# A graph layer on one core: a small memset on GpSimd behind each indirect gather

## The edit

A tile `pacer` of 128x2 is added, and a semaphore `paced`. Behind each gather of logits and each gather of values GpSimd sets this tile to zero, and before each of these memsets but the first it waits until the one before has ended. Nothing reads the tile.

```diff
+        pacer = sb("pacer", [128, 2])
...
+            paces = [0]
+
+            def pace():
+                if paces[0]:
+                    eng.wait_ge(S["paced"], paces[0])
+                eng.memset(pacer[:, :], 0.0).then_inc(S["paced"], 1)
+                paces[0] += 1
+
             def gather_logits(k):
...
                         eng.indirect_dma_start(out=ELP[:, g, c, :], out_offset=None, in_=el_tab[:, :],
                                                in_offset=bass.IndirectOffsetOnAxis(ap=src_i[:, t:t + 1], axis=0)).then_inc(logits_in[k % 2], 16)
+                        pace()
...
                     eng.indirect_dma_start(out=ring[:, slot, :], out_offset=None, in_=val_tab[:, :],
                                            in_offset=bass.IndirectOffsetOnAxis(ap=src_i[:, 2 * u + s:2 * u + s + 1], axis=0))\
                         .then_inc(gathered[u % PAIRS], 16)
+                    pace()
```

More of the change, by code:

```diff
@@ L353, in gps_layer @@
             pool_step pool_passed tops_loaded node_ready tops_below tops_psum looked_up_a looked_up_b starts_moved edge_rows iota_ready
-            weights_kept tile_free vals_ready slots_ready hots_ready hots_psum onehot_free acc_free welr_ready
+            weights_kept tile_free vals_ready paced slots_ready hots_ready hots_psum onehot_free acc_free welr_ready
             xn_transposed fq_read kt_psum lq_read vg_psum v_copied fk_read fk_psum kt_copied qt_psum
```

## What the kernel has to compute

```python
el = jnp.einsum('nhf,hf->nh', feat_src, attn_l)
er = jnp.einsum('nhf,hf->nh', feat_dst, attn_r)
e = el[src] + er[dst]                       # gather of 8 logits per edge
...
a = exp_e / jnp.maximum(denom[dst], 1e-16)
msg = feat_v[src] * a[:, :, None]           # gather of a row of 512 values per edge
rst = jax.ops.segment_sum(msg, dst, num_segments=N)
...
x = x + gnn(xn, src, dst, ...) + mix(xn)
x = x + ffn(layernorm(x))
```

## Baseline

| | |
|---|---|
| median of 3 runs | 3017.13 us (3007.68 to 3018.58) |
| the profiled execution's own time, its span | 3008.12 us, 3006.2 us |
| busy TensorE, weight loads | 2502.4 us (83%), 1752.4 us (58%) |
| busy VectorE, ScalarE, GpSimd | 1587.1 us (53%), 981.2 us (33%), 1750.9 us (58%) |
| gathers of logits, L577, x782 | 752.2 us busy, 962 ns each; 238.6 us idle before them |
| gathers of values, L619, x782 | 752.9 us busy, 963 ns each; 363.1 us idle before them |
| first and last start, L577 | 160.6 us, 1229.8 us |
| first and last start, L619 | 1507.9 us, 2566.6 us |
| chain that ended last | PE 56%, DVE 14%, DMA 13%, issue 8%, POOL 3% |

### Its profile

The page is one execution under the profiler, slowest core; times in us unless marked ns, Lnnn a source line. Parts: engine busy times, 40 slices in busy tenths (PEclk is TensorE's granted clock), DMA queues, the critical chain, the costliest instruction groups (busy, mean ns, idle before and its releaser), DMA issues.

```text
span 3006.2 us, 47101 instructions
## 1 busy us (share of the span) xinstructions
PE 2502.4 (83%) x10400; PEld 1752.4 (58%) x10401; DVE 1587.1 (53%) x2908; ACT 981.2 (33%) x2528; POOL 1750.9 (58%) x1810
## 2 busy tenths in 40 slices
PE   3749999999999997888349888898999888724998
PEld 2437666666666664444237566676777776623443
DVE  5722222222222225888987566666777766666332
ACT  1412222222222221000237555565666655500111
POOL 6267777777777777200067777777777765000453
PEclk9979999999999999999669999999999989856999
DMA  5341111111111113322057777777787876400111
GB/s 156 118 129 34 31 31 31 31 31 31 31 31 31 29 24 98 98 97 100 30 150 213 213 220 220 219 223 224 228 240 231 239 217 199 152 25 8 48 53 34
DMA packets 160454, 341.53 MB, mean 114 GB/s; under 512 B 54509, under 2 KB 69733, under 8 KB 160270
## 3 DMA queue, kind: packets, MB, share of 16 engines
q0 software_dynamic: 101376, 225.55, 28.4%
q1 hardware_dynamic: 53340, 98.99, 10.1%
q10 hardware_dynamic: 5682, 16.37, 1.7%
HBM read 287.30 MB, written 55.66 MB: 114 GB/s over the span
## 4 chain that ended last, share of the span: by engine, by line
PE 56%; DVE 14%; DMA 13%; issue 8%; DVEq 4%; POOL 3%; SPq 1%; ACTq 1%; ACT 1%; POOLq 0%
PE ps L665 54%; DMA R<-val_tab,src_i 6%; DMA work<-in_x_dram 3%; POOL R L619 3%; DMA xm_tab<-work 2%; DVE work L1389 1%; DVEq L1505 1%; DVE R L1505 1%; DMA R<-in_L_gnn_b_dst_dram 1%; DVEq L256 1%; DVE work L1599 1%; PE ps L968 1%; DVEq L1494 1%; DVE R L1454 1%; ACTq L1003 1%
## 5 line engine op out<-in xcount | busy, mean ns | idle before, releaser
L665 PE MATMUL ps<-R,work 128*125 (+3 forms) x5168 | 1599.6, 466 | 129.5 <-DVE R L1505 75.0
L665 PEld LDWEIGHTS ps<-R,work 128*125 128x125 f32 (+1 forms) x5168 | 958.4, 192 | 676.1 <-issue 544.6
L619 POOL DMA_INDIRECT R<-val_tab,src_i x782 | 752.9, 963 | 363.1 <-issue 163.3
L577 POOL DMA_INDIRECT R<-el_tab,src_i x782 | 752.2, 962 | 238.6 <-issue 238.0
L1505 DVE TENSOR_TENSOR R<-R,ps (+1 forms) x782 | 509.2, 693 | 126.0 <-DVE ps L1494 115.3
L665 PE MATMUL ps<-work,R 128*128 128x250 f32 x1600 | 358.1, 382 | 36.5 <-DVE work L1323 36.5
L1145 ACT ACTIVATE work<-work 128x125 f32<-128x125 f32 x882 | 272.3, 309 | 321.4 <-PE ps L665 287.4
L1142 ACT ACTIVATE work<-work,negdst 128x125 f32<-128x125 f32 x882 | 346.5, 393 | 71.0 <-issue 43.7
L665 PEld LDWEIGHTS ps<-work,R 128*128 128x128 f32 x1600 | 307.9, 194 | 73.4 <-issue 36.6
L1335 DVE TENSOR_TENSOR R<-ps,R 125x512 f32<-125x512 f32 x50 | 34.6, 692 | 359.2 <-PE ps L665 359.2
L643 POOL DMA_INDIRECT R<-out_dram,work x56 | 55.8, 997 | 221.0 <-DVEq L1672 204.2
(11 more groups left out here) (263 smaller groups left out, 2240.3 us busy)
## 6 DMA issues: line engine op xcount, KB each, us to landing
work<-in_x_dram SPq DMA_DIRECT2D x50, 500.0 KB
val_tab<-R SPq DMA_DIRECT2D x50, 253.9 KB
R<-el_tab,src_i POOLq DMA_INDIRECT x782
R<-val_tab,src_i POOLq DMA_INDIRECT x782, 3.8
work<-R SPq DMA_DIRECT2D x25, 500.0 KB, 3.3
xm_tab<-work ACTq DMA_DIRECT2D x25, 500.0 KB
work<-xm_tab SPq DMA_DIRECT2D x50, 250.0 KB
out_dram<-R SPq DMA_DIRECT2D x50, 250.0 KB
```

What stands on the lines that cost most here:

```text
L577: eng.indirect_dma_start(out=ELP[:, g, c, :], out_offset=None, in_=el_tab[:, :], in_offset=bass.IndirectOffsetOnAxis(ap=src_i[:, t:t + 1], ...
L619: eng.indirect_dma_start(out=ring[:, slot, :], out_offset=None, in_=val_tab[:, :], in_offset=bass.IndirectOffsetOnAxis(ap=src_i[:, 2 * u + ...
L665: return pe.matmul(o, l, r, start=start, stop=stop)
```

## A guess before measuring

GpSimd was taken to bound the edge stage: 0.16 us per gather adds 125 us per stage, free in the logits, some 50 us absorbable in the edge stage; about +100 us gives 3120 us, range 3060 to 3310 us.

## Measured

The edit hardly moved the run time (+0.17%).

The changed kernel took 3013.68 us (median of 34 runs, 3005.14 to 3022.21), the kernel before 3009.12 us in the same series; the ratio is 1.0017, 95% interval [1.0009, 1.0024]. So 1,564 memsets cost about 5 us, where about 100 us were forecast.

The account below looks back on a forecast made before the run.

Parts of the forecast that it names:

- GpSimd sets the pace of the edge stage: Edge stage: 782 gathers of value rows at a 1.25 us period, issued without a break at first; TensorE sets the end late.
- A memset costs 0.10 us, and the next instruction starts 0.06 us after it, so each gather comes 0.16 us later: Behind each of 782 + 782 gathers: 0.16 us more per gather, 125 us in each stage.
- The 0.60 us in front of the one gather that followed a memset may be the price of the alternation: Gathers behind memsets: 0.60 us gap instead of 0.30, surcharge 0.40 to 0.45 us; about +280 us in edge stage at 0.42.
- The slack behind the gathers of logits covers the cost there: First 782 gathers: 218.9 us of slack makes 125 us free; at 0.45 us each, 350 us needed, delay 50 to 100 us.
- Some 50 us of the waits for TensorE can be absorbed: Edge stage, mostly late: of GpSimd's 80.6 us waiting, some 50 us absorb added time, leaving +75 to +125 us at 0.16 us.
- the memset runs inside the 0.30 us and the time stays: Gap before the next gather: memset fits inside, gather not later, time stays 3017 us; chance of within 0.5% was 0.12.

## Afterwards

### Why the prediction was wrong

The main cause of the measured outcome: the memset runs inside the 0.30 us that stands in front of every gather anyway. The forecast had added the memset's length to the distance between two gathers. Two gathers that follow each other directly start 1.25 us apart (the period), 0.95 us of busy time and 0.30 us of gap. With the 128x2 memset between them the gap is 0.11 us of memset and 0.19 us of nothing, and they start 1.26 us apart, so the kernel took 3013.68 us instead of 3009.12 us, where about 100 us more were forecast. What was varied behind the gathers of values, and what the traces show:

| between two gathers | its length | gap after it | from the gather's end to the next | period | time against before |
|---|---|---|---|---|---|
| nothing | | | 0.30 us | 1.25 us | 1 |
| memset 1x1 | 0.09 us | 0.22 us | 0.31 us | 1.25 us | 0.9987 |
| memset 128x2, behind the logits too | 0.11 us | 0.19 us | 0.30 us | 1.26 us | 1.0017 |
| two memsets 128x1 | 0.15 us | 0.16 us | 0.31 us | 1.25 us | 1.0011 |
| memset 128x128 | 0.22 us | 0.17 us | 0.39 us | 1.33 us | 1.0086 |
| memset 128x512 | 0.54 us | 0.16 us | 0.70 us | 1.65 us | 1.0742 |
| memset 128x2, next gather waits for it | 0.11 us | 0.80, 0.27 us in turn | 0.91, 0.38 us | 1.86, 1.34 us | 1.0648 |

Read from the top, the gather keeps its 0.30 us to the gather before it while the memset grows to 0.15 us; beyond that it keeps 0.16 to 0.17 us to the memset, and any further length of the memset is added to the period. The memset of the change, at 0.11 to 0.12 us, lies inside. This rule was read from the rows with 0.11, 0.22 and 0.54 us and then held in two runs that were made to test it, 0.09 and 0.15 us. What GpSimd does in the 0.30 us, and why 0.16 us of it must follow a memset, no run shows.

Point by point:

- *GpSimd sets the pace of the edge stage* was right. With a memset of 0.54 us behind the gathers of values the kernel took 3233.38 us, 221 us more, and with one of 0.22 us 3036.28 us, 24 us more. Had the stage hung on another engine throughout, neither would have moved the time.
- *A memset costs 0.10 us, and the next instruction starts 0.06 us after it, so each gather comes 0.16 us later* is the step that failed. The memset's own length was right (0.11 us), but both terms were put on top of the 0.30 us in front of the next gather, as if that gap could only begin when the memset was over. The measured surcharge is under 0.01 us per gather. The 0.06 us came from two memsets in a row, the second of which waited for the first, and says nothing of a gather behind a memset that it doesn't wait for.
- *The 0.60 us in front of the one gather that followed a memset may be the price of the alternation* was wrong too, and it stretched the range upwards. That gather waited for the memset's semaphore; in the change no gather waits for a memset. The same 0.60 us stand in the changed trace, in front of the same first gather, and 0.19 us in front of the next ones. With a wait for the 128x2 memset put in front of each next gather of values, the kernel took 3206.28 us. The wait was the costly part of that row and not the memset.
- *The slack behind the gathers of logits covers the cost there*: it was hardly needed, 218.93 us became 214.20 us, and in the kernels with no memset behind the logits it was 217.3 to 226.2 us. Whether a large surcharge would fit in there was not tried. The forecast's sum for that case was off too: 350 us less 219 us of slack is a delay of some 130 us, not 50 to 100 us.
- *Some 50 us of the waits for TensorE can be absorbed* was a fair size: with the memset of 0.54 us 299 us were added to the gathers of values, and they took 247 us more. But of the 80.6 us from which it was judged some 35 us were the ordinary 0.30 us in front of 115 gathers, and no waiting.
- The other side that was named, *the memset runs inside the 0.30 us and the time stays*, is what happened. The row "0.30 <-issue" was the warning: "issue" means that the profile knows no reason for the gap, so it may not be counted as serial with a new instruction.

On the waits the Trainium skill, page "Perfetto Trace Analysis", section "GPSIMD Engine Instruction", has an instruction go from a wait queue into the execution FIFO only once its semaphores are satisfied, and says to time GpSimd by the spacing from start to start rather than by reported durations. The traces here are in line with both: a gather that waited for the memset's semaphore started 0.38 or 0.91 us after the gather before it had ended, where 0.30 us were enough with the same memset not waited for, and the period tells the same as the time in each run of the table. The division of a period into memset and gap does rest on the reported ends, and is so much less certain than the period itself.

The 5 us that remain are small but clear of noise. The median gather of values is 952 ns instead of 946 ns in the changed kernel, and 782 times 6 ns is 4.7 us. That fits, but it was not isolated, and the profiled spans differ by only 2.4 us.

### What to carry to other kernels

A gap in front of a software-prepared DMA that the profile puts down to "issue" may be room for a short instruction of the same engine: here 0.15 us per gather were free, while 0.22 us cost 0.08 us of the period. Price an inserted instruction by what it does to the start-to-start period, and before adding its length to a period, consider that it may overlap a gap already counted. What made such an instruction dear was a semaphore between it and the next gather, most of all in front of gathers that waited for another semaphore as well, so let nothing wait for it that need not. And before counting a wait as room that can absorb a delay, take off the gap that stands there without any wait.

### What was not expected of the hardware

Two indirect gathers in a row keep 0.30 us from end to start, yet a gather behind a memset of 0.15 us or more that it doesn't wait for starts 0.16 to 0.17 us after that. A gather that waits on the semaphore of the memset just in front of it starts 0.80 us after it where the wait is an instruction of its own (396 gathers), and 0.27 us after it where it is not (377 of 385). Moving the waits was not tried, so the cause stays open, as does the cause of the 0.60 us in front of the first gather of logits, which waits for a memset of 128x16 with no such instruction between. Two memsets without a wait between them took 0.15 us together, where one of 128x2 takes 0.11 us.
